# Gate stage of a transformer layer: late tiles' chains moved into the next chunk's query products, weight rounding split into pieces

### Which function is being tuned?

```python
def layer(x):                                   # x: 8 x 4096 x 1024, float32
    h = layernorm(x)
    q = elu(h @ Wq + bq) + 1.0                  # 16 heads of 64
    k = elu(h @ Wk + bk) + 1.0
    v = h @ Wv + bv
    kv = einsum('bhsd,bhse->bhde', k, v)        # over all 4096 tokens
    attn = einsum('bhsd,bhde->bhse', q, kv)
    x = x + layernorm((sigmoid(h @ Wg + bg) * attn) @ Wo + bo)
    h = bit_linear(layernorm(x), w1)            # 1024 -> 4096
    h = silu(depthwise_conv1d(h, conv_w, conv_b))   # 3 taps along the tokens
    return x + layernorm(bit_linear(h, w2))     # 4096 -> 1024

def bit_linear(x, w):
    scale = 127.0 / clip(max(abs(x), axis=-1), 1e-5)
    xq = clip(round(x * scale), -128, 127) / scale      # per token
    s = 1.0 / clip(mean(abs(w)), 1e-5)
    wq = clip(round(w * s), -1, 1) / s                  # ternary weights
    return xq @ wq.T
```

### What was edited?

In the gate stage, of the four tiles of a chunk the chains of the first two stay between the output products and the gate multiplies; those of the last two (`late`, `late + 1`) are run at the start of, and after the second eviction of, the next chunk's query products, with their transposes after the fourth and seventh of the eight. xqb gets two buffers, amx and its semaphores four. `gav_low` is moved into the query evictions. SyncE's queue issues the next input load ahead of the chunk's stores, and the FFN weights are loaded in the last pass of the gate stage. In stage one `ternary_item` becomes three pieces in other places of the tile's loop, and the store of the rounded weights follows one tile later.

```diff
-        xqb = sb2("xqb", [128, D], BF16)
+        xqb = sb2("xqb", [128, 2, D], BF16)
         xqs = sb2("xqs", [128, 2, 8, 128], BF16)
-        amx = sb2("amx", [128, 2, 4])
+        amx = sb2("amx", [128, 4, 4])
...
             for n in range(8, 24):
                 w_load(n)
-            for j in range(1, NC2 + 1):
-                if j < NC2:
-                    xt_load(j)
-                for i in range(4 * (j - 1), 4 * j):
-                    x2_store(i)
-                    if i + 2 < NT:
-                        xr_load(i + 2)
-                    if i >= 1:
-                        quantised_store(i - 1)
+            for j in range(NC2 + 1):
+                if j + 1 < NC2:
+                    xt_load(j + 1)
+                if j == NC2:
+                    e.wait_ge(s_qmm, 64)
+                    for n in range(4):
+                        cols = slice(n * 1024, (n + 1) * 1024)
+                        e.dma_start(out=w1q[:, :, cols],
+                                    in_=w1q_d[:, cols].rearrange("(c p) h -> p c h", p=128)).then_inc(s_w1l[n], 16)
+                    e.wait_ge(s_gmm, 64)
+                    for n in range(4):
+                        e.dma_start(out=w2q[:, 8 * n:8 * (n + 1), :],
+                                    in_=w2q_d[n * 1024:(n + 1) * 1024, :].rearrange("(s p) d -> p s d", p=128)
+                                    ).then_inc(s_w2l[n], 16)
+                if j >= 1:
+                    for i in range(4 * (j - 1), 4 * j):
+                        x2_store(i)
+                        if i + 2 < NT:
+                            xr_load(i + 2)
+                        if i >= 1:
+                            quantised_store(i - 1)
             quantised_store(NT - 1)
             e.wait_ge(s_xt, 256)
             for b in range(2):
                 e.wait_ge(s_x2s[b], 256)
                 e.wait_ge(s_xr[b], 256)
                 e.wait_ge(s_xqs[b], 256)
-                e.wait_ge(s_ivs[b], 256)
             for b in range(4):
+                e.wait_ge(s_ivs[b], 128)
                 e.wait_ge(s_w2ld[b], 96)
             barrier(e, s_b2)
...
             chunk_load(0)
-            for n in range(4):
-                cols = slice(n * 1024, (n + 1) * 1024)
-                e.dma_start(out=w1q[:, :, cols],
-                            in_=w1q_d[:, cols].rearrange("(c p) h -> p c h", p=128)).then_inc(s_w1l[n], 16)
             chunk_load(1)
-            for n in range(4):
-                e.dma_start(out=w2q[:, 8 * n:8 * (n + 1), :],
-                            in_=w2q_d[n * 1024:(n + 1) * 1024, :].rearrange("(s p) d -> p s d", p=128)
-                            ).then_inc(s_w2l[n], 16)
             residual_load(0)
...
-                n = i - TERN0
+                n = i - TERN0 - 1
...
                             mm.then_inc(s_mm, 1)
+                            if j >= 2 and k == 0 and fo in (3, 6):
+                                quantised_transpose(4 * (j - 2) + (2 if fo == 3 else 3))
                 if j >= 1:
+                    if j == NC2:
+                        quantised_transpose(4 * (j - 2) + 2)
+                        quantised_transpose(4 * (j - 2) + 3)
...
-                        if tl >= 2:
-                            quantised_transpose(i - 2)
+                    quantised_transpose(4 * (j - 1))
...
-                    quantised_transpose(4 * j - 2)
-                    quantised_transpose(4 * j - 1)
+                    quantised_transpose(4 * (j - 1) + 1)
+            quantised_transpose(NT - 2)
+            quantised_transpose(NT - 1)
...
+                late = 4 * (j - 2) + 2
+                if j >= 2:
+                    tile_chain(late)
                 if j < NC2:
                     for fo in range(8):
                         n = 8 * j + fo
...
                         a.activation(out=q_hb[:, fo, :], in_=qf[:, n % 2, :], func=AF.Identity).then_inc(s_qh, 1)
                         if j == 0:
                             w_high(8 + fo)
+                        if j >= 2 and fo == 1:
+                            tile_chain(late + 1)
+                        if j >= 2 and fo in (3, 6):
+                            quantised_evict(late + (0 if fo == 3 else 1))
                     if j == 0:
                         for n in range(16, 24):
                             w_high(n)
...
                             a.wait_ge(s_gal, 8 * (j - 1) + fo + 1)
                         a.activation(out=gT[:, fo, :], in_=pr5[(24 * j + 8 + fo) % 5][:, :], func=AF.Sigmoid,
                                      bias=bgcol[:, fo:fo + 1], scale=1.0).then_inc(s_sig, 1)
+                else:
+                    quantised_evict(late)
+                    tile_chain(late + 1)
+                    quantised_evict(late + 1)
                 if j >= 1:
-                    for tl in range(3):
-                        i = 4 * (j - 1) + tl
-                        if tl == 2:
-                            quantised_evict(i - 2)
-                        tile_chain(i)
+                    i0 = 4 * (j - 1)
+                    tile_chain(i0)
+                    tile_chain(i0 + 1)
+                    quantised_evict(i0)
                 if j < NC2:
                     for pr in range(8):
                         n = 8 * j + pr
...
                             a.wait_ge(s_omm, 8 * j)
                         a.activation(out=gav_h[:, pr, :], in_=gT[:, pr, :], func=AF.Identity).then_inc(s_gah, 1)
                 if j >= 1:
-                    i = 4 * j - 1
-                    quantised_evict(i - 2)
-                    tile_chain(i)
-                    quantised_evict(i - 1)
-                    quantised_evict(i)
+                    quantised_evict(4 * (j - 1) + 1)
+            tile_chain(NT - 2)
+            quantised_evict(NT - 2)
+            tile_chain(NT - 1)
+            quantised_evict(NT - 1)
             barrier(a, s_b2)
...
-            def ternary_item(n):
-                k = 0 if n < 8 else 1
+            def ternary_above(n):
                 v.wait_ge(s_qld[n % 2], 16 * (8 + n // 2 + 1))
                 v.wait_ge(s_wsc, 1)
                 if n >= 1:
                     v.wait_ge(s_q2, n)
-                own.done(v.tensor_scalar(out=qpos[:, :], in0=qstage[:, n % 2, :], scalar1=wsc[:, k:k + 1],
+                own.done(v.tensor_scalar(out=qpos[:, :], in0=qstage[:, n % 2, :], scalar1=wsc[:, n // 8:n // 8 + 1],
                                          scalar2=0.5, op0=OP.mult, op1=OP.is_gt))
-                v.tensor_scalar(out=qneg[:, :], in0=qstage[:, n % 2, :], scalar1=wsc[:, k:k + 1],
+
+            def ternary_below(n):
+                v.tensor_scalar(out=qneg[:, :], in0=qstage[:, n % 2, :], scalar1=wsc[:, n // 8:n // 8 + 1],
                                 scalar2=-0.5, op0=OP.mult, op1=OP.is_lt).then_inc(s_qrd, 1)
+
+            def ternary_join(n):
+                own.wait()
...
                     offset(v, st1[:, (i + 2) % 4, :], s_pow, s_fac, i + 3)
+                if 0 <= i - TERN0 - 1 < 16:
+                    ternary_join(i - TERN0 - 1)
+                if i + 2 < NT:
...
                     v.tensor_scalar(out=ktmp[:, :], in0=kb[:, :], scalar1=0.0, scalar2=None,
                                     op0=OP.min).then_inc(s_kmin, 1)
+                    if 0 <= i - TERN0 < 16:
+                        ternary_above(i - TERN0)
                     v.wait_ge(s_kexp, i + 1)
                     v.scalar_tensor_tensor(out=kb[:, :], in0=kb[:, :], scalar=1.0, in1=ktmp[:, :], op0=OP.add,
                                            op1=OP.max).then_inc(s_kf, 1)
+                    if 0 <= i - TERN0 < 16:
+                        ternary_below(i - TERN0)
                     v.wait_ge(s_kh, i + 1)
                     if i >= 2:
                         v.wait_ge(s_kvm, i - 1)
                     v.scalar_tensor_tensor(out=k_l[:, b, :], in0=k_h[:, b, :], scalar=-1.0, in1=kb[:, :],
                                            op0=OP.mult, op1=OP.add).then_inc(s_kl, 1)
-                if 0 <= i - TERN0 < 16:
-                    ternary_item(i - TERN0)
...
-                if i >= 2:
-                    v.wait_ge(s_ivs[i % 2], 16 * (i // 2))
+                if i >= 4:
+                    v.wait_ge(s_ivs[i % 4], 16 * (i // 4))
...
-                if i >= 1:
-                    v.wait_ge(s_tr3, i)
-                v.tensor_scalar(out=xqb[:, :], in0=o, scalar1=-MAGIC, scalar2=None, op0=OP.add).then_inc(s_xqb, 1)
+                if i >= 2:
+                    v.wait_ge(s_tr3, i - 1)
+                v.tensor_scalar(out=xqb[:, i % 2, :], in0=o, scalar1=-MAGIC, scalar2=None, op0=OP.add).then_inc(s_xqb, 1)
+
+            def gav_low(n):
+                pr = n % 8
+                v.wait_ge(s_gah, n + 1)
+                if n >= 8:
+                    v.wait_ge(s_omm, n // 8 * 8)
+                v.scalar_tensor_tensor(out=gav_l[:, pr, :], in0=gav_h[:, pr, :], scalar=-1.0,
```

(42 more changed lines are left out.)

### What does the profiler show before the change?

One profiled execution on the slowest core, in us unless ns is written; L12 is line 12 of the kernel. 1 busy time (PEld: TensorE's weight loads), 2 busy tenths in 40 slices (PEclk: granted clock), 3 DMA queues, 4 the chain that ended last, 5 costly groups with the idle time before them and its releaser, 6 DMA issues.

```text
span 3649.2 us, 47507 instructions; the slowest of 8 cores (3624.9 to 3649.2 us)
## 1 busy us (share of the span) xinstructions
PE 2857.5 (78%) x15660; PEld 1491.7 (41%) x15660; DVE 2001.8 (55%) x3523; ACT 1290.5 (35%) x1833; POOL 555.7 (15%) x618
## 2 busy tenths in 40 slices
PE   3999998896995775939395866852788889888887
PEld 1455444443442332414142332321455555555553
DVE  3445677653424233231414132243889889888885
ACT  3652222231323222221313132232445545545453
POOL 0111111110000000000000000000124434433445
PEclk9999999998997897969697887976999999999999
DMA  8662334303202112040502122126010110100101
GB/s 214 227 217 80 135 122 155 116 35 115 88 5 46 32 35 47 21 61 4 78 1 59 23 44 38 35 49 130 31 39 32 47 46 32 62 31 32 62 24 47
DMA packets 139459, 245.99 MB, mean 67 GB/s; under 512 B 62032, under 2 KB 88656, under 8 KB 137168
## 3 DMA queue, kind: packets, MB, share of 16 engines
q1 hardware_dynamic: 131664, 217.77, 22.6%
q0 software_dynamic: 7552, 25.18, 1.8%
HBM read 175.79 MB, written 67.13 MB: 67 GB/s over the span
## 4 chain that ended last, share of the span: by engine, by line
PE 41%; DVE 21%; issue 14%; DMA 10%; ACT 8%; SPq 2%; POOL 2%; DVEq 1%; ACTq 0%; POOLq 0%
PE pr L635 18%; PE ph L681 5%; DMA inv<-amx 5%; PE po L652 5%; PE pk L554 4%; PE pv L554 4%; DMA xl_b<-xntl 3%; DVE ph L1188 3%; DVE hb L1183 3%; DVE Y L1197 2%; PE po2a L695 2%; DVE hq L1243 2%; PE po2b L695 2%; POOL st L289 1%; ACT ph L883 1%
## 5 line engine op out<-in xcount | busy, mean ns | idle before, releaser
L681 PE MATMUL ph<-xqT,w1q_s 128*128 128x258 bf16 x4096 | 553.8, 278 | 124.3 <-DVE Y L1197 93.5
L681 PEld LDWEIGHTS ph<-xqT,w1q_s 128*128 128x128 fp8e4 x4096 | 394.5, 99 | 319.4 <-issue 198.1
L883 ACT ACTIVATE ph<-hb,cbcol,w1col 128x256 f32<-128x256 f32 x512 | 289.9, 566 | 546.9 <-DVE hb L1183 546.0
L289 POOL TENSOR_TENSOR st<-st,cst 128x1 f32<-128x1 f32 x96 | 80.7, 841 | 1875.3 <-DVE st L283 1863.4
L695 PE MATMUL po2a<-w2q_s,hq 128*128 128x512 fp8e4 x1024 | 307.9, 382 | 15.8 <-ACT ff L894 13.0
L520 POOL TENSOR_TENSOR Y<-Y,sc2B 128x512 f32<-128x512 f32 x256 | 306.4, 1227 | 78.7 <-ACT sc2B L929 78.5
L695 PE MATMUL po2b<-w2q_s,hq 128*128 128x512 fp8e4 x1024 | 307.9, 383 | 0.0
L1197 DVE SCALAR_TENSOR_TENSOR Y<-hb,w2col,ph 128x256 f32<-128x256 f32 x512 | 246.5, 481 | 71.5 <-DVE ph L1188 42.2
L1088 DVE TENSOR_TENSOR ot<-po,boB 128x512 f32<-128x512 f32 x64 | 42.7, 688 | 416.0 <-PE po L652 414.3
L1188 DVE SCALAR_TENSOR_TENSOR ph<-hb,w0col,ph 128x256 f32<-128x256 f32 x512 | 244.6, 478 | 4.0 <-ACT ph L883 3.6
L635 PE MATMUL pr<-xh_b,wq_h 128*128 128x512 f16 x512 | 133.7, 408 | 140.6 <-DMA xl_b<-xntl 111.1
(11 more groups left out here) (183 smaller groups left out, 4709.2 us busy)
## 6 DMA issues: line engine op xcount, KB each, us to landing
qstage<-w1t SPq DMA_DIRECT2D x16, 2048.0 KB, 9.7
qstage<-w2t SPq DMA_DIRECT2D x16, 2048.0 KB, 10.2
xin<-x SPq DMA_DIRECT2D x32, 512.0 KB, 12.2
xr<-x SPq DMA_DIRECT2D x32, 512.0 KB, 4.1
x<-xr SPq DMA_DIRECT2D x32, 512.0 KB, 7.4
x2in<-x SPq DMA_DIRECT2D x16, 1024.0 KB, 4.9
out<-x2in SPq DMA_DIRECT2D x32, 512.0 KB, 5.0
xqT<-xqt SPq DMA_DIRECT2D x16, 516.0 KB, 4.4
```

The lines of the kernel that those rows point to most:

```text
L681: mm = t.matmul(out=ph[g % 3][:, 0:258], lhsT=w1q[:, c, s * 128:(s + 1) * 128], rhs=xqT[:, k % 2, c, :], start=(c == 0), stop=(c == 7))
L883: a.activation(out=ph[g % 3][:, 0:256], in_=hb[:, g % 4, 1:257], func=AF.Identity, bias=cbcol[:, s:s + 1], scale=wcol[1][:, s:s + 1]).then ...
```

### How long did it take before?

| | |
|---|---|
| time, median of three | 3660.6 us (3657.49 to 3813.01) |
| the profiled execution's own time | 3650.8 us |
| its span, slowest core | 3649.2 us |
| busy PE / VectorE / ScalarE / GpSimd | 78% / 55% / 35% / 15% |
| PE busy from 1080 to 1380 us (gate stage) | 204.27 of 300 us, granted clock 0.84 |
| PE busy from 230 to 1010 us (mostly stage one) | 698.59 of 780 us, granted clock 0.94 |
| PE busy from 2280 us to the end | 1095.80 of 1369 us, granted clock 0.93 |

### Did it help?

The kernel now needs 8.5% less time.

The kernel after takes 3348.9 us (median), 0.9153 of before (95% interval 0.913 to 0.9175): 8.5% faster. The times are medians over all executions; in some of these the cores of one die ran at a lower granted clock and took longer, and the ratios leave those out.

The account below looks back on a forecast made before the run. Latency, not an engine's busy time, was taken to bound the gate stage; 3660 - 285 (gate chunks) - 35 (weight rounding) = 3340 us, the last chunk about even, range 3285 to 3410 us.

Parts of the forecast that it names:

- The weight rounding: Stage one: TensorE waits 37.6 us for vb; subtraction and comparisons now fill VectorE's waits, 35 us gained.
- the last chunk: Gate stage's end: late chains unhidden, 20 to 30 us; early FFN weights and transfer waits lost give about that back.
- What bounds the gate stage: Gate stage: latency, not busy time; TensorE waits for four serial 15 us chains with transfers of about 16 us between.
- The length of a chunk after: Gate stage: a chunk falls from 205 us to 157 us, 48 less.
- a gap of 60 us: Gate stage, left in the gap: two output products 21 us, two chains with evictions 33, gate multiplies 6.
- The 12 us: Query products: second late tile's transpose needs ScalarE's copy at about 48 us, TensorE reaches it at 37; 12 added to 85.
- Where the gain comes from: Gate stage: two of four chains leave the gap and amx gets four buffers; 285 us over six periods.
- The sum over the chunks: Gate stage: 48 us less a chunk, given as 285 us over six periods.
- The slower case, a transfer of 15 us for every tile: Gate stage: xr and xqs rings make each tile meet a transfer; 217 us a chunk, 3732 us; chance 0.02.

### Why was the prediction right, and which of its steps were not?

The main cause of the gain is the gate stage: each of six chunks fell from 203.0 to 157.8 us, 271 of the 307 us between the two profiled executions. About half of it comes from the place of the input load in the queue and somewhat less than half from the two moved chains. With the queue's order changed alone a chunk took 179.1 us and the kernel 0.9707 of before; with the buffers as well 177.8 us and 0.9643; with the chains moved in addition (and `gav_low` with them) 157.8 us. That split is for this order of adding: the chains were not moved without the load. The chunks of 179.1 and 177.8 us, and the 158 to 159 us with the chains moved and amx at two buffers, are of one chip; whether the 203.0 is, the record doesn't say. The weight rounding brought another 59.6 us, and the last chunk cost 22.5.

- **What bounds the gate stage: right.** The forecast said latency, not busy time: four serial chains with transfers between them while TensorE waits. TensorE's waits in a chunk fell from 65.7 to 21.9 us while the work stayed the same.
- **The length of a chunk after: right, 157 us forecast, 157.8 measured.** It was put together from a gap of 60 us and query and gate products of 85 + 12 us; in the chunk from 1188.5 to 1347.4 us of the trace the gap is 58.2 (to the next query product at 1246.6) and the products take 100.7. The 12 us were priced as the wait of the second late tile's transpose for ScalarE's copy of the first; the trace has it with 13.9 us in this chunk.
- **Where the gain comes from: wrong.** The forecast credited the moved chains and the four amx buffers, and gave the queue's order no term of its own. The store of amx stood in the chain with 16.4 us, but VectorE waited for it only 10.0 us in such a chunk, and with amx put back at two buffers in the changed kernel the time stayed (0.9171 against 0.9153, intervals overlapping). The input load was waited for 19.4 us, and its order was worth 2.9% by itself. Put behind two tiles' stores in the changed kernel, the load cost 2.8% again (about 1% on the cores of the faster die). The sum came out because it was built from what is left after the change, which needs no split of what went away; that the load would not be waited for was taken for granted in it, and held because the change moved the load too.
- **The sum over the chunks: 285 us forecast, 271 measured.** The period before was read from one pair of chunks, 205 us; the mean of six is 203.0, and 157.8 are left where 157 were forecast. The sum also has a slip: six times 48 is 288, not 285.
- **The weight rounding: right in kind, too small, 35 us forecast, 59.6 measured.** The forecast took the 37.6 us that TensorE waited. After ten of the 14 waits the engine also ran slowly for a while: in the kernel before, behind one wait of 2.35 us, two groups of eight matmuls took 2.57 us each from start to start, later ones 1.73. Over the ten that loses 19.4 us; 37.6 + 19.4 = 57.0. With the rounding put back in one piece the kernel took 3396.7 us, 2.2% more by the ratios, and the last kv product came 61 us later.
- **The last chunk: wrong, forecast about even, measured 22.5 us longer.** The weights loaded early were booked as a gain, and no run shows one. With the loads back at the start of the FFN that stretch took 221 to 229 us instead of 240 to 245, and the kernel 0.9081 of before instead of 0.9153. In the queue the early loads stand ahead of the last tiles' stores and residual loads, which the last chains wait for, and their issue alone held the queue for 42.1 us. But with the loads early and amx at two buffers the stretch also took 219 to 229 us, on another chip than that of the run with the loads put back; so how much of the 22.5 us the loads cost, and how much the transfers of that stretch, stays open.
- **The slower case, a transfer of 15 us for every tile: did not come** in the middle chunks, whose chain has no transfer. In the last chunk it did: six transfers of 9 to 22 us stand on the chain.

That the whole came within 9 us is partly luck, since the errors offset one another: 14 us too much for the chunks, 25 too little for the rounding, and 22 at the end that were not forecast.

That a load waits behind waits that are not its own agrees with the Trainium skill, "DMA: Bandwidth & Descriptors", "Anatomy of one DMA — SWDGE (gpsimd) path": semaphore waits are taken by the issuing sequencer before dispatch, not by the DMA engines. That section is on the path of GpSimd, the queue here is SyncE's. The trace agrees: before, the input load went out at 1396.7 us, 1.75 us after the residual load that had waited for a store to land, and about 100 us after the products that free its buffer.

The slow groups behind a wait agree with the Trainium skill, "TensorE: Matmul & The Clock Gate", "What's actually happening": the array's clock is 1.2 GHz by default and 2.4 GHz when busy. The trace agrees: with the rounding put back, a group of eight behind a wait took 3.37 us from start to start and later ones 1.73, near the factor of two between these levels. The granted clock in stage one (470 to 791 us after, 470 to 850 before) was 0.96 before and 1.00 after, in one chunk of the gate stage 0.84 and 0.94.

### What carries over to other kernels?

A queue issues in program order, so a load that could start at once is only as early as the slowest wait written ahead of it: look at the issue time of each load against the event that frees its buffer, here 100 us apart, before taking chains apart. A piece of the chain of waits is no price: the store of amx had 16 us on it, and two more buffers (with a second one for xqb) were worth 0.6% of the time with the old chains, and two for amx nothing measurable with the moved ones. And a prefetch can be paid for by whatever stands behind it in the same queue, here 42.1 us of issue ahead of stores that were waited for: look for a place where nobody waits for that queue.

### What did the runs show of the hardware that was not expected?

Short waits of TensorE cost about one and a half times their length: 37.6 us of waits and 19.4 us of slow matmuls behind ten of the 14. And issuing is not always short: in the six chunks of the kernel after, the queue's loads and stores took 0.3 to 0.7 us to issue, one of them 1.6, but eight weight loads of 1 MB each, issued one after the other, took 42.1 us, 5.3 us a load, and the store behind them 5.98. Issued behind the barrier the same eight took 23.9 us, 3.0 us a load. The first four landed 29.1 us after issue, against 12.6 us behind the barrier; issued early with amx at two buffers they landed after 19 to 22 us over the cores (issues in the traces of the kernel after and of the one with the loads put back; KB each, median us to landing):

```profile
w1q_s<-w1q SPq DMA_DIRECT2D x4, 1024.0 KB, 29.1
```

```profile
w1q_s<-w1q SPq DMA_DIRECT2D x4, 1024.0 KB, 12.6
```

What held the issue back wasn't tried.
